# A graph layer on one core: a different split between adjacency and gathered groups, one-hots four batches ahead, the mixer summed in routing

## Chip, cores, metric

One Trainium2 core runs one launch of the whole layer. The metric is the device time of that launch in microseconds, median over the runs; the profile is of one further execution.

## The reference, cut to what matters

x is 6250 nodes by 256 channels, float32; there are 206250 edges (src, dst, weight), sorted by dst, self loops included.

```
xn = layernorm(x)
h  = relu(xn @ w1 + b1); agg[dst] += ew * h[src]; h = relu(bn(agg @ w2 + b2))     # then a second bn and relu
h  = relu(h @ w1' + b1'); agg[dst] += ew * h[src]; h = relu(bn(agg @ w2' + b2'))  # second convolution
gnn = relu(bn(h) + xn)
mix = xn @ M / N + b_out      # M from w_qkv, w_out and the 8 blocks keys.T @ values, keys and values instance-normalised
x = x + gnn + mix
x = x + top-2 of 8 experts over layernorm(x)
```

## The kernel before

The stages run one after the other, each a block of five instruction streams (TensorE, VectorE, ScalarE, GpSimd, SP) with semaphores between them.

**Start stage** (`start_stage`): loads x, norms it, makes h of the first convolution in SBUF (`m.h`, 49 tiles of 128 nodes) and in DRAM (`d.h`), stores the transposed normed x (`d.xT`). It also finds, by comparisons and two rounds of indirect DMAs (`RUNS` = 13 each), the edges of the first `ND` = 3200 destinations, pair by pair, and leaves three numbers of each edge slot in `m.fields`: low part of the source, key, weight.

**Conv stage** (`conv_stage`), twice: building (first convolution) and reloading (second). Both sum the edges in two ways.
- The first 3200 destinations, 25 tiles of 128, by *adjacency*: `out = sum over 49 source tiles of adj_block.T @ m.h`. `apply` (L708 to L722) issues the 49 products. While building, the blocks are made on chip: VectorE makes one-hot matrices of 8 destination pairs at a time (`hot`, L828 to L843: comparison of the key L840, comparison of the low part L841, weight L843), TensorE multiplies them (`make`, L698 to L707), ScalarE copies the result into `adj` (`move`, L650), SP stores it to DRAM for the second convolution (L580). There are `BATCHES` = 8 such batches in a tile. Reloading loads 3136 KB a tile instead.
- All further destinations by *gathered groups* of 512 edges: `GROUPS` = 200 at the end of the edge list. GpSimd gathers 4 x 128 rows of h (L627), VectorE makes a 64-wide selection matrix (`select`, L816), TensorE sums (`group`, L696), VectorE adds the window to `m.agg` (`add`, L825) and copies the indices of the group four further on (`index`, L810). Rows have 4 slots (`SLOTS`): a gather waits for the index copy, the index copy follows the add.

One turn of the loop does one destination tile and `G` = 8 groups; there are `T` = 25 turns. The order inside a turn is written by hand: `HOT_AT`, `BUILD_AT`, `APPLY_AT` say behind which group each batch and each range of blocks stands. At the end of a turn ScalarE copies the sum (L654), TensorE transposes it (L727), VectorE adds it (L849). The one-hot buffers are two, so a batch's comparisons wait until the products two batches before are done.

When reloading, each turn also carries two node tiles of the mixer (`keys_values` L735, ScalarE's copy and squares, VectorE's `variance` and `scale`, `dots` L743).

**Norm stage** (`batch_norm_stage`), twice: `agg @ w2 + b2`, statistics, scale, relu, in chunks of 512 nodes. In the second one TensorE makes the mixer's matrix `w_mix` and then, tile by tile, the bias (a one-row product, L1112) and `xT @ w_mix` (L1114); VectorE adds x (L1194) and SP stores `x_mixed`. Beside it VectorE adds the residual (L1187) and ScalarE applies the last relu (L1146).

**Routing** (`route_stage`): 7 blocks of 7 tiles. ScalarE stages the channel-major gnn output (L1377), TensorE transposes it (`turn_gnn`, L1337), VectorE adds `x_mixed` (L1420), norms twice (L1439), TensorE transposes (L1345) and multiplies for the logits (L1357, L1359), VectorE picks two experts and places, GpSimd scatters rows (L1324). TensorE's order in a block is: `turn_gnn` of the next block, then this block's transposes and logits.

Experts (L1590 on) and the combining stage follow.

## Time and profile before

| | us |
|---|---|
| median of 3 runs | 4411.08 |
| lowest, highest | 4406.98, 4416.02 |
| the profiled execution, own time | 4431.11 |
| its span | 4429.5 |

| engine | busy us | share |
|---|---|---|
| TensorE, products | 3750.2 | 85% |
| TensorE, weight loads | 3439.4 | 78% |
| VectorE | 2180.4 | 49% |
| GpSimd | 1992.2 | 45% |
| ScalarE | 786.3 | 18% |

The building loop runs from about 209 to 1846 us, the reloading loop from 2003 to 3152, the last norm stage from 3169 to 3409, routing to about 3613, the experts to about 4333. In the rows, PE is TensorE's products and PEld its weight loads, DVE is VectorE, ACT ScalarE, POOL GpSimd, SPq a DMA issued by SP. A float32 product shows as two records, so a group of 8 products is x16. Busy times overlap and can't be added across engines.

### The profile page before, as it was taken

What the parts mean: (1) busy time and instruction counts of PE and PEld (TensorE: products, weight loads), DVE (VectorE), ACT (ScalarE), POOL (GpSimd) and SP (SyncE); (2) the same over time, 40 slices, a digit from 0 to 9 for tenths busy, and PEclk for the clock granted to TensorE, in tenths of its full rate; (3) what the DMA queues carried; (4) which work ended last, traced back from release to release, by engine and by line L of the source; (5) the groups of instructions that cost most, each with busy time, mean ns of one, the idle gap of its engine ahead of it and who ended that gap; (6) DMA issues with size and microseconds to landing.
All of it is one profiled execution on the core that took longest, in us unless ns stands there. A gap on an engine that the chain in (4) does not pass through costs nothing. (4 is left out here: it accounts for less than half of the span.)

```text
span 4429.5 us, 70691 instructions
## 1 busy us (share of the span) xinstructions
PE 3750.2 (85%) x22183; PEld 3439.4 (78%) x22184; DVE 2180.4 (49%) x5278; ACT 786.3 (18%) x1404; POOL 1992.2 (45%) x1904
## 2 busy tenths in 40 slices
PE   0589989999998898868999999999868739999891
PEld 0489888888988888637999999999634639999891
DVE  5755455455545545354333333333242755565665
ACT  0210011011001101160111101111130523333331
POOL 2155555554565555206666666666200541111234
PEclk9888988998899999888999999999955559999995
DMA  4433333333333333335545444454312442111136
GB/s 123 135 125 105 116 119 113 109 121 116 106 118 118 111 108 122 128 134 181 184 158 187 158 167 167 160 187 154 111 49 88 142 138 76 59 59 59 54 95 186
DMA packets 247169, 547.79 MB, mean 124 GB/s; under 512 B 47007, under 2 KB 146451, under 8 KB 243515
## 3 DMA queue, kind: packets, MB, share of 16 engines
q0 software_dynamic: 92416, 254.60, 19.6%
q1 hardware_dynamic: 150309, 287.46, 17.9%
q10 hardware_dynamic: 4346, 4.80, 0.4%
q14 instruction: 81, 0.66, 0.0%
q8 instruction: 17, 0.28, 0.0%
HBM read 384.71 MB, written 161.96 MB: 123 GB/s over the span
## 5 line engine op out<-in xcount | busy, mean ns | idle before, releaser
L627 POOL DMA_INDIRECT sb_build_rows<-h,sb_build_idx x800 | 881.9, 1102 | 754.9 <-DVE sb_build_idx L810 552.3
L627 POOL DMA_INDIRECT sb_reload_rows<-h,sb_reload_idx x800 | 771.2, 964 | 506.0 <-DVE sb_reload_idx L810 285.0
L706 PE MATMUL ps_build_made<-sb_build_key_hot,sb_build_low_hot 128*128 128x98 f32 x3200 | 508.5, 329 | 125.8 <-DVE sb_build_key_hot L843 125.6
L706 PEld LDWEIGHTS ps_build_made<-sb_build_key_hot,sb_build_low_hot 128*128 128x128 f32 x3200 | 483.8, 241 | 143.3 <-DVE sb_build_key_hot L843 143.2
L720 PE MATMUL ps_reload_out<-sb_h,sb_reload_adj 128*128 128x256 f32 x2450 | 590.2, 393 | 0.0
L720 PEld LDWEIGHTS ps_reload_out<-sb_h,sb_reload_adj 128*128 128x128 f32 x2450 | 558.6, 304 | 19.0 <-issue 11.7
L720 PE MATMUL ps_build_out<-sb_h,sb_build_adj 128*128 128x256 f32 x2450 | 573.1, 390 | 0.0
L720 PEld LDWEIGHTS ps_build_out<-sb_h,sb_build_adj 128*128 128x128 f32 x2450 | 548.8, 305 | 0.0
L696 PE MATMUL ps_build_part<-sb_build_sel,sb_build_rows 128*128 128x64 f32 x3200 | 434.6, 295 | 40.7 <-DMA sb_build_rows<-h,sb_build_idx 29.1
L696 PEld LDWEIGHTS ps_build_part<-sb_build_sel,sb_build_rows 128*128 128x128 f32 x3200 | 428.2, 213 | 51.7 <-issue 48.2
L696 PEld LDWEIGHTS ps_reload_part<-sb_reload_sel,sb_reload_rows 128*128 128x128 f32 x3200 | 386.4, 193 | 13.0 <-issue 9.4
L696 PE MATMUL ps_reload_part<-sb_reload_sel,sb_reload_rows 128*128 128x64 f32 x3200 | 381.6, 273 | 5.2 <-DVE sb_reload_sel L816 3.8
L825 DVE TENSOR_TENSOR sb_agg<-ps_build_part,sb_agg 128x128 f32 x200 | 58.5, 292 | 523.7 <-PE ps_build_part L696 511.2
L650 ACT ACTIVATE sb_build_adj<-ps_build_made 128x784 f32<-128x784 f32 x200 | 164.8, 824 | 768.6 <-PE ps_build_made L706 768.6
L1697 PE MATMUL ps_ex_out<-sb_ex_w_high,sb_ex_hT_high 128*128 128x256 f32 x832 | 249.3, 300 | 47.0 <-DVE sb_ex_hT_low L1744 47.0
L825 DVE TENSOR_TENSOR sb_agg<-ps_reload_part,sb_agg 128x128 f32 x200 | 58.5, 292 | 452.0 <-PE ps_reload_part L696 435.5
L1686 PE MATMUL ps_ex_hidden<-sb_ex_xT_high,sb_ex_w_high 128*128 128x256 f32 x832 | 238.5, 287 | 20.7 <-DVE sb_ex_w_low L1735 14.1
L816 DVE TENSOR_SCALAR sb_reload_sel<-sb_iota,sb_dst,sb_ew 128x64 f32<-128x64 f32 x804 | 199.9, 329 | 91.5 <-issue 87.9
L841 DVE TENSOR_TENSOR sb_build_low_hot<-sb_fields,sb_iota 128x1024 f32<-128x1024 f32 x200 | 243.8, 1219 | 0.0
L1697 PE MATMUL ps_ex_out<-sb_ex_w_high,sb_ex_hT_low 128*128 128x256 f32 x832 | 241.5, 290 | 0.0
L1697 PE MATMUL ps_ex_out<-sb_ex_w_low,sb_ex_hT_high 128*128 128x256 f32 x832 | 241.5, 290 | 0.0
L1686 PE MATMUL ps_ex_hidden<-sb_ex_xT_high,sb_ex_w_low 128*128 128x256 f32 x832 | 237.8, 286 | 0.0
(316 smaller groups left out, 5234.5 us busy)
## 6 DMA issues: line engine op xcount, KB each, us to landing
adj<-sb_build_adj SPq DMA_DIRECT2D x200, 392.0 KB
sb_reload_adj<-adj SPq DMA_DIRECT2D x25, 3136.0 KB, 12.0
sb_raw<-W POOLq DMA_DIRECT2D x14, 1024.0 KB, 6.9
sb_ex_x<-routed SPq DMA_DIRECT2D x54, 256.0 KB
expert_out<-sb_ex_y SPq DMA_DIRECT2D x52, 256.0 KB, 2.2
sb_build_rows<-h,sb_build_idx POOLq DMA_INDIRECT x800, 2.8
sb_reload_rows<-h,sb_reload_idx POOLq DMA_INDIRECT x800, 2.8
h<-sb_h SPq DMA_DIRECT2D x98, 128.0 KB, 1.7
```

The lines of the kernel that those rows point to most:

```text
L627: pool.indirect_dma_start(rows[:, s, c, :], None, d.h[:, :], bass.IndirectOffsetOnAxis(ap=idx[:, s, c:c + 1], axis=0)).then_inc(gathered[s ...
L650: nc.scalar.activation(to, k.made[:, i % 2, :, 0:PB // 2 * KEYS], ACT.Copy).then_inc(k.moved, 1)
L696: last = nc.tensor.matmul(part[s % 2][:, b, :], rows[:, s, c, b * P:(b + 1) * P], sel[:, s % 2, c, :], start=c == 0, stop=c == GC - 1)
L706: last = nc.tensor.matmul(k.made[:, i % 2, q // (PB // 2), at:at + KEYS], k.low_hot[:, i % 2, q, :], k.key_hot[:, i % 2, q, :], start=True ...
L720: last = nc.tensor.matmul(out, blocks(s)[:, :, i], m.h[:, i, :], start=i == 0, stop=i == NT - 1)
L816: last = nc.vector.tensor_scalar(sel[:, s % 2, c, :], m.iota[:, 0:W], m.dst[:, at], m.ew[:, at], ALU.is_equal, ALU.mult)
L825: nc.vector.tensor_tensor(to, part[j % 2][:, :, :], to, ALU.add).then_inc(added, 1)
L841: nc.vector.tensor_tensor(k.low_hot[:, s, :, :], field(0, P), steps(P), ALU.is_equal).then_inc(k.hit, 1)
L1686: last = nc.tensor.matmul(hidden[:, h, :], w1[still][:, c, h * P:(h + 1) * P], xT[moving][:, c, :], start=c == 0 and k == 0, stop=c == CB ...
L1697: last = nc.tensor.matmul(out[:, a, :], hT[still][:, h, a * P:(a + 1) * P], w2[moving][:, h, :], start=h == 0 and k == 0, stop=h == HB - 1 ...
```

## The change

- **Border.** `G, T` go from 8, 25 to 12, 20: 2560 destinations by adjacency, 240 gathered groups, 12 in each of 20 turns. The edge slots shrink from 1600 to 1280 pairs (`RUNS` 13 to 11), 160 batches for 200, 980 adjacency products for 1225.
- **One-hots ahead.** Four one-hot buffers for two; four batches are made before the loop, and in turn t group j makes batch 4 + j (of the next tile from j = 4 on), between the selection and the add of that group. Keys are kept in bfloat16, weights in float32 (`m.keys`, `m.pair_ew`), ScalarE writes them with two instructions.
- **Blocks.** `APPLY_AT` spreads the 49 blocks over groups 4 to 11, `RELOAD_AT` over groups 0 to 10.
- **Mixer tiles.** Three a turn in 16 turns, one in the next, none in the last three.
- **Mixer sum.** The loop of 49 tiles leaves the second norm stage, with the load of x and the store of `x_mixed`. Routing loads `d.x` and `d.xT` and sums `xT @ w_mix` into the same PSUM tile as the gnn output, which is now brought in by products with the identity. `b_out` is added by ScalarE's staging, which is now two instructions a tile.
- **Loads.** `w1`, `b1c` of the second convolution are loaded in the first norm stage, its `w2` at the start of the second.

```
-G, T = 8, 25
+G, T = 12, 20
-HOT_AT = {0: (0, 1), 1: (2, 3, 4), 2: (5, 6, 7)}
+MIXES = G // SLOTS
+MIXED_TURNS = NT // MIXES // 2 * 2
+AHEAD = 4
 BUILD_AT = {1: (0, 1, 2), 2: (3, 4, 5), 3: (6, 7)}
-APPLY_AT = {4: (0, 13), 5: (13, 25), 6: (25, 37), 7: (37, 49)}
+APPLY_AT = {j: ((j - 4) * NT // (G - 4), (j - 3) * NT // (G - 4)) for j in range(4, G)}
+RELOAD_AT = {j: (j * NT // (G - 1), (j + 1) * NT // (G - 1)) for j in range(G - 1)}
...
-                s = i % 2
+                s = i % AHEAD
...
-                dve.sem_inc(k.built, 2)
+                dve.sem_inc(k.built, AHEAD)
+                for i in range(AHEAD):
+                    hot(0, i)
                 with dve.Fori(0, T) as t:
                     for j in range(G):
                         select(t * G + (j + 1), (j + 1) % SLOTS)
-                        for i in HOT_AT.get(j, ()):
-                            hot(t, i)
+                        if j < BATCHES:
+                            hot(t, AHEAD + j)
                         add(t * G + j, j)
...
+                sp.dma_start(w2[:, :, :], d.cw2[1].rearrange("(c p) n -> p c n", p=P)).then_inc(w2_loaded, 16)
...
-                for t in range(NT):
-                    if t >= 2:
-                        pe.wait_ge(mix_added, t - 1)
-                    nc.tensor.matmul(mixed_psum[:, t % 2, 0:C], m.ones[0:1, :], m.b_out[0:1, :], start=True, stop=False)
-                    for c in range(CB):
-                        last = nc.tensor.matmul(mixed_psum[:, t % 2, 0:C], xT[:, t, c, :], m.w_mix[:, c, :], start=False, stop=c == CB - 1)
-                    last.then_inc(mixed, 1)
...
             def turn(k, s):
+                sp.wait_ge(gnn_turned, k * BT + 2 * BT)
+                load_xT(k + 2, s)
                 store(k, s)
...
-            def turn_gnn(k):
+            def turn_gnn(k, s):
+                pe.wait_ge(xT_loaded[s], (k - s) * 8 + 16)
...
                     for c in range(CB):
-                        last = nc.tensor.transpose(out[:, c * P:(c + 1) * P], gT_tile[:, j, c, :], m.ident[:, :])
+                        nc.tensor.matmul(out, xT[:, s, j, c, :], m.w_mix[:, c, :], start=c == 0, stop=False, skip_group_check=True)
+                    for c in range(CB):
+                        last = nc.tensor.matmul(out[:, c * P:(c + 1) * P], gT_tile[:, j, c, :], m.ident[:, :], start=False,
+                                                stop=c == CB - 1, skip_group_check=True)
...
-                    nc.scalar.activation(gT_tile[:, j, :, :], m.agg[:, :, at], ACT.Copy).then_inc(staged, 1)
+                    for b in range(CB):
+                        last = nc.scalar.activation(gT_tile[:, j, b, :], m.agg[:, b, at], ACT.Identity, bias=m.b_out[:, b:b + 1])
+                    last.then_inc(staged, 1)
```

## Rows read from the trace of the kernel before

**Rows 1.** Windows: stretch, length, busy us (count) per engine, PEclk, DMA share, GB/s
```profile
1001.30:1066.20 64.90, 60.40 (x356) 58.98 (x356) 34.67 (x73) 6.94 (x9) 33.97 (x33) 0.87 0.36 114
1001.30:1036.70 35.40, 30.93 (x194) 29.88 (x194) 29.43 (x48) 6.12 (x8) 12.43 (x10) 0.76 0.32 112
1036.70:1066.20 29.50, 29.48 (x165) 29.10 (x163) 5.24 (x26) 0.82 (x1) 21.54 (x24) 1.00 0.40 117
2500.00:2545.50 45.50, 45.50 (x263) 41.70 (x263) 15.74 (x59) 5.20 (x8) 32.52 (x35) 1.00 0.51 174
3169.00:3221.00 52.00, 50.00 (x129) 24.20 (x130) 17.11 (x30) 17.86 (x33) 0.00 (x0) 0.96 0.38 154
3260.00:3409.00 149.00, 148.27 (x282) 78.62 (x282) 20.50 (x50) 1.54 (x4) 0.00 (x0) 0.50 0.26 82
3515.00:3533.00 18.00, 17.06 (x71) 14.74 (x70) 13.93 (x57) 7.74 (x19) 11.55 (x12) 0.50 0.55 186
```

**Rows 2.** Timeline, one building turn: start us, us, engine, line, operation
```profile
1004.40 0.97 DVE L840 TENSOR_TENSOR sb_build_key_hot<-sb_fields,sb_iota 128x784 f32<-128x784 f32 x1
1005.28 1.22 DVE L841 TENSOR_TENSOR sb_build_low_hot<-sb_fields,sb_iota 128x1024 f32<-128x1024 f32 x1
...
1030.43 1.87 PEld L696 LDWEIGHTS ps_build_part<-sb_build_sel,sb_build_rows 128*128 128x128 f32 x16
...
1032.22 1.87 PEld L706 LDWEIGHTS ps_build_made<-sb_build_key_hot,sb_build_low_hot 128*128 128x128 f32 x16
...
1046.13 5.37 PEld L720 LDWEIGHTS ps_build_out<-sb_h,sb_build_adj 128*128 128x128 f32 x24
...
1067.36 1.99 PE L696 MATMUL ps_build_part<-sb_build_sel,sb_build_rows 128*128 128x64 f32 x16 [0.27 <-issue]
```

**Rows 3.** Timeline, GpSimd's gathers in the same turn
```profile
1011.88 2.98 POOL L627 DMA_INDIRECT sb_build_rows<-h,sb_build_idx  x1 [10.01 <-DVE sb_build_idx L810]
...
1015.16 1.70 POOL L627 DMA_INDIRECT sb_build_rows<-h,sb_build_idx  x1 [0.31 <-issue]
...
1043.53 0.95 POOL L627 DMA_INDIRECT sb_build_rows<-h,sb_build_idx  x1 [0.30 <-issue]
1044.79 0.95 POOL L627 DMA_INDIRECT sb_build_rows<-h,sb_build_idx  x1 [0.30 <-issue]
```

**Rows 4.** Windows, first building turn: GpSimd alone, then L840 alone
```profile
209.29:249.40 40.11, 30.52 (x24) 0.67 0.40 126
209.29:249.40 40.11, 7.47 (x8) 0.67 0.40 126
```

**Rows 5.** Groups by line: busy us, mean ns, idle before and its releasers
```profile
L627 POOL DMA_INDIRECT sb_build_rows<-h,sb_build_idx x800 | 881.9, 1102 | 754.9 <-DVE sb_build_idx L810 552.3 <-issue 202.6
L627 POOL DMA_INDIRECT sb_reload_rows<-h,sb_reload_idx x800 | 771.2, 964 | 506.0 <-DVE sb_reload_idx L810 285.0 <-issue 221.0
```

**Rows 6.** DMA issues: count, median us from issue to landing
```profile
sb_reload_rows<-h,sb_reload_idx POOLq DMA_INDIRECT x800, 2.8
```

**Rows 7.** Timeline, the reloading loop's first gather and last add
```profile
2002.83 0.95 POOL L627 DMA_INDIRECT sb_reload_rows<-h,sb_reload_idx  x1 [143.57 <-DVE sb_reload_idx L810]
...
3151.49 0.42 DVE L849 TENSOR_TENSOR sb_agg<-ps_reload_out,sb_agg 128x256 f32<-128x256 f32 x1
```

**Rows 8.** Timeline, second norm stage
```profile
3245.08 16.46 ACT L1146 ACTIVATE sb_agg<-sb_agg,sb_bn_shift  x26 [2.81 <-DVE sb_agg L1187]
...
3406.60 2.08 PE L1114 MATMUL ps_norm_mixed_psum<-sb_w_mix,sb_norm_xT 128*128 128x256 f32 x4
```

**Rows 9.** Timeline, one routing block
```profile
3515.38 2.26 ACT L1377 ACTIVATE sb_rt_gT_tile<-sb_agg 128x256 f32 x7
3515.93 3.25 PE L1337 MATMUL ps_rt_acc<-sb_ident,sb_rt_gT_tile 128*128 128x128 f32 x14 [0.89 <-ACT sb_rt_gT_tile L1377]
...
3518.97 1.06 PE L1345 MATMUL ps_rt_turned<-sb_ident,sb_rt_xn 128*128 128x128 f32 x4
```

**Rows 10.** Groups by line, start stage
```profile
L222 DVE TENSOR_REDUCE sb_before<-sb_compared 128x1 f32<-128x1024 f32 x13 | 15.9, 1220 | 0.5
```

More of the change, by code:

```diff
@@ L39, with mix_turns, mixes @@
 KEYS = 2 * NT
-RUNS = -(-PAIRS // P)
+RUNS = -(-PAIRS // P) + 1
 RUN = P + 1
 FIRSTS = 1024
-assert FAST * GC <= NCH and SLOTS == 4 and G % SLOTS == 0 and NT % (G - 1) == 0
-HOT_AT = {0: (0, 1), 1: (2, 3, 4), 2: (5, 6, 7)}
-BUILD_AT = {1: (0, 1, 2), 2: (3, 4, 5), 3: (6, 7)}
-APPLY_AT = {4: (0, 13), 5: (13, 25), 6: (25, 37), 7: (37, 49)}
+assert FAST * GC <= NCH and SLOTS == 4 and G % SLOTS == 0
+MIXES = G // SLOTS
+MIXED_TURNS = NT // MIXES // 2 * 2
+AHEAD = 4
+assert BATCHES <= G and BATCHES % AHEAD == 0 and PAIRS + AHEAD * PB <= RUNS * P
+BUILD_AT = {1: (0, 1, 2), 2: (3, 4, 5), 3: (6, 7)}
+APPLY_AT = {j: ((j - 4) * NT // (G - 4), (j - 3) * NT // (G - 4)) for j in range(4, G)}
+RELOAD_AT = {j: (j * NT // (G - 1), (j + 1) * NT // (G - 1)) for j in range(G - 1)}
+def mix_turns(eng, body, looped=MIXED_TURNS):
+    with eng.Fori(0, looped // 2) as i:
+        for s in range(2):
+            body(i * 2 + s, s)
+    for t in range(looped, T):
+        body(t, t % 2)
+def mixes(t, h):
+    return not isinstance(t, int) or t * MIXES + h < NT
 HEADS, DH = 8, 64
@@ L596, in turn @@
                 def turn(t, s):
-                    for h in range(2):
-                        if not isinstance(t, int) or 2 * t + 2 + h < NT:
-                            sp.wait_ge(k.kv_ready, t * 2 + (h + 1))
-                            load_x(t * 2 + (2 + h), h)
-                    sp.wait_ge(out_ready, t + 1)
-                    load_adj(t + 2, s)
-                tiles(sp, turn, count=T - 2)
-                sp.wait_ge(k.kv_ready, 2 * (T - 2) + 1)
-                load_x(NT - 1, 0)
+                    for h in range(MIXES):
+                        if not isinstance(t, int) or t * MIXES + h + 2 < NT:
+                            sp.wait_ge(k.kv_ready, t * MIXES + (h + 1))
+                            load_x(t * MIXES + (h + 2), (s * MIXES + h) % 2)
+                    if not isinstance(t, int) or t + 2 < T:
+                        sp.wait_ge(out_ready, t + 1)
+                        load_adj(t + 2, s)
+                mix_turns(sp, turn, MIXED_TURNS - 2)
             def slow(g):
@@ L679, in body @@
                 def body(t, s):
-                    for h in range(2):
-                        if not isinstance(t, int) or 2 * t + h < NT:
-                            square(t * 2 + h, h)
-                            root(t * 2 + h, h)
+                    for h in range(MIXES):
+                        if mixes(t, h):
+                            square(t * MIXES + h, (s * MIXES + h) % 2)
+                            root(t * MIXES + h, (s * MIXES + h) % 2)
                     copy_out(t)
-                tiles(act, body, count=T)
+                mix_turns(act, body)
         @block.tensor
@@ L740, in dots @@
                 pe.wait_ge(k.scaled, t + 1)
-                ends = is_last(t)
+                ends = isinstance(t, int) and t == NT - 1
                 for b in range(INNER // P):
@@ L763, in body @@
                         group(t * G + j, j)
[L764 to L771 removed]
+                        h = j // SLOTS
+                        if mixes(t, h) and j % SLOTS == 0:
+                            keys_values(t * MIXES + h, (s * MIXES + h) % 2)
+                        if j in RELOAD_AT:
+                            apply(t, s, *RELOAD_AT[j])
+                        if mixes(t, h) and j % SLOTS == SLOTS - 1:
+                            dots(t * MIXES + h, (s * MIXES + h) % 2)
                     turn(t)
[L773 removed]
+                mix_turns(pe, body)
             def slow(g):
@@ L1093, in body @@
                 last.then_inc(product, 1)
+            if mixing:
+                pe.wait_ge(w2_loaded, 16)
             chunks(pe, body)
```

111 lines of the change are left out of this document (43 added, 68 removed).

## The prediction

> **What bounds the kernel now.** I read the slices of the page first (where TensorE is busy and at what clock), then the windows by stage, then one turn of each loop in the timeline, then who waited for whom. [rows 1] give the windows. In a turn of the building loop (64.9 us, 25 turns) TensorE is busy 60.4 us at a granted clock of 0.87; the loss is all in the first 35.4 us, where the clock is 0.76 and VectorE is busy 29.4 us with one-hots; the other 29.5 us run at 1.00 without a gap. A turn of the reloading loop (45.5 us, 25 turns) is TensorE alone, 45.5 of 45.5 us at 1.00. The mixer loop of the last norm stage holds 149 us on TensorE at clock 0.50. The two conv loops and that loop are 64.9 x 25 + 45.5 x 25 + 149 = 2909 of 4429.5 us.
>
> **GpSimd is the engine to watch.** In [rows 3] the gathers start 1.26 us apart (0.96 busy, 0.30 of issue) when nothing holds them. A turn has 8 groups of 4, so 40.3 us: hidden in 64.9, and in 45.5. With 12 groups it is 48 x 1.26 = 60.5 us.
>
> **Part 1, the building loop.** TensorE at full clock needs 1.87 us for a group and for a batch of one-hot products, and 5.37 us for 24 adjacency blocks' records, 0.224 each; the turn-around is 1.2 us, from the last block at 1066.2 to the next turn's group at 1067.4 [rows 1, 2]. New turn: 12 groups + 8 batches = 37.4, 98 records 21.9, turn-around 1.2: 60.5 us. Old work by the same count is 53.0 in 64.9 us. With four batches ahead, batches 0 to 3 lie ready and the gaps in front of the products go; VectorE's batch costs 0.97 + 1.22 [rows 2] and, for the weights (L843, as long as the keys), 0.97 again: 3.2 us, 25 us a turn, now one per group. VectorE's order changes too: the one-hot of a group stands ahead of that group's add, and waits for a product batch; behind it are queued the add and the index copy for which GpSimd waits four groups on. Counted from the landing of the turn's first group of rows: the second lands at 5.0, its sums and the first products end at 8.9, the one-hot at 12.1, add and copy at 12.6; GpSimd is through its three further groups at 15.1 less some 2 us by which it runs ahead of landings (2.8 from issue to landing [rows 6]), 13.1. Just hidden.
>
> GpSimd is 60.5 us plus what VectorE does to it. A gather that starts while a one-hot comparison runs is stretched: 2.98 us in place of 0.96 [rows 3]. The nearest row for a GpSimd that never rests is the first turn: 24 gathers took 30.5 us [rows 4], 7.6 more than 24 x 0.955, beside 8 batches, so 0.94 us per batch. Bounds: 0.6 (mean 1102 against 964 ns over 800 gathers and 200 batches [rows 5] is 0.55, with GpSimd often idle), and 2.0 (the worst single gather, 2.98 - 0.96). I take 0.94, the row with the steady GpSimd. Turn: 60.5 + 8 x 0.94 = 68.0 us, above TensorE's 60.5, which may lose a few us to its clock without showing. The end of the loop: first gather at 209.3 (the window of [rows 4] begins with it) + 960 x 1.26 + 164 x 0.94 + 3 (first index waits behind four extra batches) + 10 (landing, last group, last blocks, copy, transposes) = 1586. Before: 1001.3 + 13 x 64.94 = 1845.5. **-259 us.**
>
> The Trainium skill (SBUF — State Buffer, "SBUF: two separate sides") also has VectorE's two-port operations on one input lock GpSimd out, which would charge the 48 window selections a turn as well. The reloading loop speaks against it: 800 gathers beside as many selections mean 964 ns [rows 5], so selections cost nothing in the sum.
>
> **Part 2, the reloading loop.** Per turn TensorE now has 45.5 us less two mixings; 8 groups, 98 records and transposes are 15.0 + 21.9 + 0.4, so a mixing is 4.1 us. New: 22.4 + 21.9 + 0.4 + 3 x 4.1 = 57.0 us in 16 turns, 44.8 in the last three. GpSimd: 60.5. The bound changes engine. End: first gather 2002.8 [rows 7] + 960 x 1.26 + 8 (a few stretched gathers, as 964 against 955 ns) + 2.8 landing [rows 6] + 2.9 (group, adds) = 3226, before 3151.9 [rows 7]. **+74 us.** Five fewer adjacency loads of SP are hidden before and after (SP's reload queue now has three x loads a turn, each behind its own mixing). If GpSimd were quicker than the rows say, TensorE's 57.0 x 16 + 44.8 x 4 = 1091 us would leave -45 us; nothing in the trace has a gather under 1.25 us.
>
> **Part 3, the mixer leaves the last norm stage.** The loop ends at 3409.1 (3406.6 + 2.1 and the last add), the activations beside it at 3245.1 + 16.5 = 3261.5 [rows 8]: -147.6. With it go 98 DMAs of x on SP, and the landing of the last store, for which the next stage waited. Added: SP loads the second convolution's weights at the stage's start and TensorE waits for them. Each is the landing of one small DMA, 2 to 3 us as [rows 6] has it, and they cancel (bounds -2 and +2). **-148 us.**
>
> **Part 4, the mixer enters routing.** Per tile 4 records of 256 columns and 4 of 128 in place of 2 transposes, ahead of the block's own transposes in TensorE's queue. Now the seven tiles take 3.25 us and end just as the normalised tile is there: the turn starts at 3515.9, the next transposes at 3519.0 [rows 9]. No slack, so all that is added shows. At half clock a 256 record is 2.08/4 = 0.52 [rows 8] and a 128 record 3.25/14 = 0.23 [rows 9]: 3.0 us a tile, 21 us a block, +17.8. At full clock 0.224 and 0.117 (1.87/16): 1.36 a tile, 9.5 a block, +6.3. Routing runs at half now (0.50 over 18 us of a block [rows 1]). The dense products of the norm stage got 0.96 in their window, the mixer loop, with one-row weights and gaps between, 0.50 for 149 us [rows 1]. The new burst is dense, so I take a quarter of its work at half clock and the rest at full: 0.25 x 21 + 0.75 x 9.5 = 12.4 us, +9, less 1 for logits that catch the full clock. First two blocks together +12 (the first xT load, as large as x's, is ahead of x on SP), five others +8: 52, with the two activations per tile (7 whole ones take 2.3 us [rows 9]) below TensorE's pace. **+55 us**, bounds +35 and +125.
>
> The Trainium skill (TensorE: Matmul & The Clock Gate, Part 1) says that a TensorE kept busy goes to full clock. By that the 149 us loop should have risen and did not; for this block it would give the full-clock price, 5 x 6.3 + 12 = +44 in all.
>
> **Part 5, start.** Two of 13 rounds of compare and sum (the sum is 1.22 us [rows 10], the comparison about as much less) and as many slices of the slot arithmetic: **-5 us** (0 to -8).
>
> **Sum.** -259 + 74 - 148 + 55 - 5 = -283. The profiled execution took 4431.1 us (span 4429.5), 0.45% above the median 4411.1; against that median: 4411 - 283 = 4128, which I round to 4130. A measurement here tells 0.2%, about 9 us, from no change.
>
> **Rivals.**
> A. As forecast, own range 4095 to 4170: 0.42.
> B. Routing stays at half clock. For: its 0.50 now, and the mixer loop's. Seven blocks at +17.8: +125, so 4200. 0.20.
> C. The building turn is not GpSimd's 68 but 72: clock dips as now (60.5/0.87 = 69.5) plus the thin slack of 0.5 us at the turn's start, where the index waits behind a one-hot batch that waits for a product. +4 x 20: 4210. 0.17.
> D. The stretching is 0.6 per batch: -0.34 x 164 = -56: 4075. 0.13.
> E. Slower. VectorE and GpSimd fall into step, so that each batch stretches two gathers, the worst and the ordinary one (2.02 + 0.74 = 2.76 us, as at a building turn's start, where GpSimd leaves on the index copied just before). Place: the gathers of groups 0 to 7 of the building turn. (2.76 - 0.94) x 164 = +298: 4428. It decides from 0.94 + 281/164 = 2.65 us per batch. For: today's first gather of a turn is always near the worst. Against: a backlogged GpSimd doesn't leave on the index, and the first turn has 0.94. 0.03.
> Left over, 0.05: mixtures outside these.
> Range: 4065 to 4225 holds A and D, B and most of C. Faster by over 0.2%: 0.96; within: 0.01; slower: 0.03.
>
> **What will show it.** Right: gathers about 1.26 us apart through the whole reloading loop, TensorE waiting there for row DMAs, turns of 60.5 us; building turns of 68 us with TensorE waiting for gathers; the products of L706 with no wait for one-hots; the last norm stage about 95 us long; routing blocks of 22.3 + 8 us. Wrong: GpSimd waiting for indices all through a building turn (C); PEclk 0.5 in routing with blocks near 40 us (B); mean gather above 1.35 us in the building loop (E).

## The result, and the profile of the changed kernel

The changed kernel takes 4257.95 us (median of 4 runs, 4248.57 to 4265.94) against 4409.03 us (4404.23 to 4416.02) for the kernel before on the same chip: a ratio of 0.9655, 95% interval 0.9631 to 0.968. It is 151 us faster; the forecast was 4130 us with a range up to 4225, so the sign was right, and a little over half of the 281 us came.

| | before | after | forecast of the difference | found |
|---|---|---|---|---|
| first gather of the building loop | 209.3 | 200.9 | -5 | -8.4 |
| building loop, first gather to last dense add | 1636.1 | 1506.2 | -259 | -130 |
| from there to the reloading loop's first gather | 157.4 | 161.1 | 0 | +4 |
| reloading loop, first gather to last dense add | 1149.1 | 1218.5 | +74 | +69 |
| from there to the end of the span | 1277.6 | 1171.1 | -148 + 55 | -106.5 |

The column "found" sums to -172, not -151. The profiled execution of before was 22 us longer than the median of its runs, that of after (4259.4) 1.5 us. Where most of the 22 us lay can be seen further down: a kernel with the same order of work in its building loop has 1618.7 us there instead of 1636.1.

These are the windows of the changed kernel: stretch, length, then busy us (count) of PE, PEld, DVE, ACT and POOL, the granted clock, the DMA share and GB/s. They are one building turn, one reloading turn, the start of the last norm stage, the routing stage, and the two loops as wholes.

```profile
884.20:959.00 74.80, 67.11 (x425) 64.56 (x426) 40.21 (x98) 6.97 (x9) 57.76 (x49) 0.91 0.41 129
2300.00:2361.00 61.00, 59.04 (x342) 52.54 (x342) 23.25 (x90) 7.27 (x10) 46.37 (x49) 0.97 0.50 163
3107.00:3159.00 52.00, 49.94 (x128) 24.08 (x128) 17.44 (x32) 17.83 (x33) 0.00 (x0) 0.96 0.34 140
3203.00:3433.00 230.00, 159.15 (x798) 137.57 (x798) 138.69 (x581) 94.67 (x224) 93.83 (x99) 0.68 0.42 144
...
201.00:1707.00 1506.00, 1342.59 (x8400) 1284.85 (x8400) 806.96 (x1953) 139.40 (x180) 1143.97 (x960) 0.90 0.41 126
1868.00:3086.00 1218.00, 1143.36 (x6626) 1026.16 (x6626) 442.11 (x1709) 120.15 (x167) 919.44 (x960) 0.96 0.49 159
```

A building turn was forecast at 68.0 us and takes 74.8. In it TensorE is busy 67 us, and GpSimd's 57.8 busy us with 48 gaps of 0.30 make 72.2: GpSimd hardly rests. The reloading turn, forecast at 60.5, is as forecast: 20 of them take 1218.5 us from the first gather to the last add.

The groups of instructions say what fills GpSimd's time (busy us, mean ns of one | idle time before them, and its releasers). They answer to [rows 5].

```profile
L645 POOL DMA_INDIRECT sb_build_rows<-h,sb_build_idx x960 | 1144.1, 1192 | 374.1 <-issue 280.2 <-DVE sb_build_idx L827 93.8
L645 POOL DMA_INDIRECT sb_reload_rows<-h,sb_reload_idx x960 | 919.4, 958 | 439.0 <-issue 265.5 <-DVE sb_reload_idx L827 173.4
L858 DVE TENSOR_TENSOR sb_build_key_hot<-sb_keys,sb_iota 128x784 f32<-128x784 f32 (+1 forms) x164 | 158.8, 968 | 167.0 <-PE ps_build_made L724 167.0
L714 PE MATMUL ps_build_part<-sb_build_sel,sb_build_rows 128*128 128x64 f32 x3840 | 515.4, 292 | 155.8 <-DMA sb_build_rows<-h,sb_build_idx 137.4 <-DVE sb_build_sel L833 13.5 <-issue 4.4
```

The mean gather of the building loop is 1192 ns where the undisturbed one is 953: 0.239 x 960 = 229 us of stretching, 1.40 us for each of 164 batches; the forecast had 0.94. GpSimd waits 94 us for an index (21 of them before its first gather); the forecast had 3 in the loop. VectorE waits 167 us for a product batch, and TensorE 137 us for rows.

One turn shows how these hang together. First GpSimd and TensorE at the turn's start, in the timeline (start us, us, engine, line, operation, idle time before and its releaser), which answers to [rows 2, 3].

```profile
958.42 0.42 DVE L867 TENSOR_TENSOR sb_agg<-ps_build_out,sb_agg 128x256 f32 x1 [3.80 <-PE ps_build_out L745]
958.41 1.99 PE L714 MATMUL ps_build_part<-sb_build_sel,sb_build_rows 128*128 128x64 f32 x16 [0.23 <-issue]
962.19 3.67 PE L714 MATMUL ps_build_part<-sb_build_sel,sb_build_rows 128*128 128x64 f32 x16 [1.79 <-DMA sb_build_rows<-h,sb_build_idx]
965.65 7.97 PE L724 MATMUL ps_build_made<-sb_build_key_hot,sb_build_low_hot 128*128 128x98 f32 x48
...
969.49 0.97 DVE L858 TENSOR_TENSOR sb_build_key_hot<-sb_keys,sb_iota 128x784 f32<-128x784 f32 x1 [8.95 <-PE ps_build_made L724]
...
972.77 0.29 DVE L842 TENSOR_TENSOR sb_agg<-ps_build_part,sb_agg 128x128 f32 x1
...
973.91 0.95 POOL L645 DMA_INDIRECT sb_build_rows<-h,sb_build_idx  x1 [3.67 <-DVE sb_build_idx L827]
```

TensorE's sum of group 0 starts at 958.41 and takes 1.99 us, so it is done at 960.4. Its add comes at 972.77: the one-hot batch that stands ahead of it in VectorE's queue waits until 969.49 for TensorE's first product batch, which is itself late (it is through 3.8 us after the products' start at 965.65, behind a group of 3.67 us, after TensorE had waited 1.79 us for rows). GpSimd has used up its three further indices and stands still for 3.67 us. The granted clock of the two stretches:

```profile
962.00:974.00 12.00, 11.43 (x64) 11.27 (x64) 4.32 (x9) 1.99 (x3) 6.50 (x8) 0.64 0.41 132
975.00:986.00 11.00, 10.34 (x93) 10.17 (x92) 10.54 (x21) 3.10 (x4) 9.39 (x5) 1.00 0.62 206
```

TensorE begins the turn mostly at the lower of its two clocks and is at full clock from 975 on.

Then the middle of the turn.

```profile
981.76 0.95 POOL L645 DMA_INDIRECT sb_build_rows<-h,sb_build_idx  x1 [0.30 <-issue]
983.01 2.77 POOL L645 DMA_INDIRECT sb_build_rows<-h,sb_build_idx  x1 [0.30 <-issue]
986.08 0.95 POOL L645 DMA_INDIRECT sb_build_rows<-h,sb_build_idx  x1 [0.30 <-issue]
987.34 2.76 POOL L645 DMA_INDIRECT sb_build_rows<-h,sb_build_idx  x1 [0.30 <-issue]
990.41 0.95 POOL L645 DMA_INDIRECT sb_build_rows<-h,sb_build_idx  x1 [0.31 <-issue]
```

```profile
982.85 0.97 DVE L858 TENSOR_TENSOR sb_build_key_hot<-sb_keys,sb_iota 128x784 f32<-128x784 f32 x1
983.74 1.22 DVE L859 TENSOR_TENSOR sb_build_low_hot<-sb_keys,sb_iota 128x1024 f32<-128x1024 f32 x1
985.09 0.98 DVE L861 TENSOR_TENSOR sb_build_key_hot<-sb_build_key_hot,sb_pair_ew 128x784 f32<-128x784 f32 x1
986.01 0.29 DVE L842 TENSOR_TENSOR sb_agg<-ps_build_part,sb_agg 128x128 f32 x1
...
987.17 0.97 DVE L858 TENSOR_TENSOR sb_build_key_hot<-sb_keys,sb_iota 128x784 f32<-128x784 f32 x1
```

The gather of 983.01 starts inside the first comparison and ends at 985.78, 0.82 us after the second has ended (983.74 + 1.22 = 984.96). The next one starts at 986.08, just as the multiplication ends, and is untouched; the one after it starts at 987.34, 0.17 us into the next batch's first comparison (987.17). VectorE is full: select, batch, add and copy take 4.33 us and it starts over. GpSimd's 2.77 + 0.30 + 0.95 + 0.30 = 4.32 us is the same length. The two run in step, two gathers per 4.33 us instead of 3.4, through this stretch, in which VectorE never rests.

### The profile page after: what moved, and what is told of

The parts are those of the page before. It is cut to its first block and busy times, and to the rows that moved or that the text cites. A ratio compares the mean times of both kernels' runs of the same rounds, so it can differ in the third digit from the quotient of the medians.

```text
span 4257.8 us, 70976 instructions
## 1 busy us (share of the span) xinstructions
PE 3519.6 (83%) x21817; PEld 3231.3 (76%) x21818; DVE 2147.8 (50%) x5587; ACT 761.6 (18%) x1412; POOL 2399.1 (56%) x2220
## 5 line engine op out<-in xcount | busy, mean ns | idle before, releaser
L645 POOL DMA_INDIRECT sb_build_rows<-h,sb_build_idx x960 | 1144.1, 1192 | 374.1 <-issue 280.2
L645 POOL DMA_INDIRECT sb_reload_rows<-h,sb_reload_idx x960 | 919.4, 958 | 439.0 <-issue 265.5
L714 PEld LDWEIGHTS ps_reload_part<-sb_reload_sel,sb_reload_rows 128*128 128x128 f32 x3840 | 473.3, 196 | 86.9 <-DMA sb_reload_rows<-h,sb_reload_idx 40.9
L714 PE MATMUL ps_reload_part<-sb_reload_sel,sb_reload_rows 128*128 128x64 f32 x3840 | 470.8, 277 | 69.2 <-DMA sb_reload_rows<-h,sb_reload_idx 66.2
L738 PEld LDWEIGHTS ps_reload_out<-sb_h,sb_reload_adj 128*128 128x128 f32 x1960 | 463.8, 305 | 26.6 <-issue 11.7
L738 PEld LDWEIGHTS ps_build_out<-sb_h,sb_build_adj 128*128 128x128 f32 x1960 | 465.3, 307 | 15.5
L724 PE MATMUL ps_build_made<-sb_build_key_hot,sb_build_low_hot 128*128 128x98 f32 x2560 | 354.6, 305 | 15.9 <-DVE sb_build_key_hot L861 15.9
L724 PEld LDWEIGHTS ps_build_made<-sb_build_key_hot,sb_build_low_hot 128*128 128x128 f32 x2560 | 345.7, 221 | 19.0 <-DVE sb_build_key_hot L861 19.0
L833 DVE TENSOR_SCALAR sb_reload_sel<-sb_iota,sb_dst,sb_ew 128x64 f32<-128x64 f32 x964 | 241.5, 329 | 48.3 <-issue 45.6
L833 DVE TENSOR_SCALAR sb_build_sel<-sb_iota,sb_dst,sb_ew 128x64 f32<-128x64 f32 x964 | 241.4, 330 | 13.7 <-DVE sb_agg L867 13.5
L858 DVE TENSOR_TENSOR sb_build_key_hot<-sb_keys,sb_iota 128x784 f32<-128x784 f32 (+1 forms) x164 | 158.8, 968 | 167.0 <-PE ps_build_made L724 167.0
## 6 DMA issues: line engine op xcount, KB each, us to landing
sb_reload_adj<-adj SPq DMA_DIRECT2D x20, 3136.0 KB, 11.6
```

The source lines that it names most:

```text
L645: pool.indirect_dma_start(rows[:, s, c, :], None, d.h[:, :], bass.IndirectOffsetOnAxis(ap=idx[:, s, c:c + 1], axis=0)).then_inc(gathered[s ...
L714: last = nc.tensor.matmul(part[s % 2][:, b, :], rows[:, s, c, b * P:(b + 1) * P], sel[:, s % 2, c, :], start=c == 0, stop=c == GC - 1)
L724: last = nc.tensor.matmul(k.made[:, i % 2, q // (PB // 2), at:at + KEYS], k.low_hot[:, i % AHEAD, q, :], k.key_hot[:, i % AHEAD, q, :], st ...
L738: last = nc.tensor.matmul(out, blocks(s)[:, :, i], m.h[:, i, :], start=i == 0, stop=i == NT - 1)
L833: last = nc.vector.tensor_scalar(sel[:, s % 2, c, :], m.iota[:, 0:W], m.dst[:, at], m.ew[:, at], ALU.is_equal, ALU.mult)
L858: nc.vector.tensor_tensor(keys, field(1, KEYS), steps(KEYS), ALU.is_equal).then_inc(k.hit, 1)
```

## The experiments

The kernel before and the changed kernel are apart by three things: the mixer, four batches ahead (one per group), and the border. The first two runs split the change along these.

**The mixer alone** (e6): the changed kernel with

```
-G, T = 12, 20
+G, T = 8, 25
...
-RUNS = -(-PAIRS // P) + 1
+RUNS = -(-PAIRS // P)
...
-AHEAD = 4
+AHEAD = 2
+HOT_AT = {0: (0, 1), 1: (2, 3, 4), 2: (5, 6, 7)}
...
-                for i in range(AHEAD):
-                    hot(0, i)
...
-                        if j < BATCHES:
-                            hot(t, AHEAD + j)
+                        for i in HOT_AT.get(j, ()):
+                            hot(t, i)
```

> This is the change with only its mixer part: 8 groups and 25 turns, two one-hot batches ahead and the old placing of the batches, mixer sum in routing. My reading of the two traces puts the norm stage at -148 + 3 and routing at +42 to +44: it should take about 4409 - 101 = 4308 us, build loop 1636 and reload 1149 us as in the kernel before. Rival (the saving of the norm stage is given back in routing, and the whole gain of the change is from the loops): no faster than 4380.

4310.68 us (ratio 0.9771, 0.9755 to 0.9788). Building loop 1618.7 us and reloading loop 1144.6 us, both with the order of before (the keys stay in bfloat16, as in the change); from the reloading loop's last add to the end 4307.3 - 3132.4 = 1174.9 us, 102.7 fewer. Those parts of the change are worth what the forecast said, and a little more. The building loop's 1618.7 us is also 17 us below the profiled execution of before. The medians say that this is not the kernel's gain: they lie 101 us apart, and the start and the part behind the reloading loop give 100.6 of that.

**The old border** (e5), the rest of the change kept:

```
-G, T = 12, 20
+G, T = 8, 25
...
-RUNS = -(-PAIRS // P) + 1
+RUNS = -(-PAIRS // P)
```

> The whole change but for the border: 8 groups and 25 turns, four batches ahead with one batch per group. Theory 1 (each batch stretches gathers by about 1.4 us, and the border makes GpSimd the bound of both loops): GpSimd has 32 x 1.26 + 8 x 1.4 + 3 = 54.5 us a turn, TensorE 53 us at full clock, some 58 with the dips: the building turn falls from 64.9 to 57 to 60, the reloading loop stays at 1149 us; 4308 - 25 x 6 = 4150 to 4200, faster than the whole change (4258). The border is then what costs time. Rival (the border is worth what the smaller number of adjacency tiles says, 5 turns of products less): slower than 4258, about 4300.

4175.6 us (0.9473, 0.9447 to 0.9498). Theory 1's numbers hold: turn 57.6 us, building loop 1456.2. (The reloading loop, 1176.0 us instead of 1149, was not expected; see the last section.) So four batches ahead give 4310.7 - 4175.6 = 135 us, and the border costs 4258.0 - 4175.6 = 82 us as it stands in the change. The forecast never priced the two apart. By its own counts the border had nothing to bring: 25 turns of 53.0 us are 1325, 20 of 68.0 are 1360, and the reloading loop grows by 74. What was lost by it is the subject of the other runs.

**Add and index ahead of the batch** (e1), new border as all that follow unless said:

```
-                        if j < BATCHES:
-                            hot(t, AHEAD + j)
                         add(t * G + j, j)
+                        if j < BATCHES:
+                            hot(t, AHEAD + j)
```

> The whole change, with the building loop's add and index copy put ahead of the group's one-hot batch. Theory 2 (the index for GpSimd's next group stands behind a batch that waits for a product; 2.7 to 3.7 us a turn): the idle time of GpSimd before L645 falls from 94 us to under 30, the turn from 74.8 to about 71.5, the time to 4190 to 4205. Theory 1 alone (stretching is the loss, the order matters not): 4250 to 4265, GpSimd's wait turned into more stretching, mean gather above 1192 ns.

4138.64 us (0.938, 0.9364 to 0.9395), 119 us below the changed kernel by swapping two lines, twice what theory 2 gave. Its turn is 68.8 us. The gatherings' row:

```profile
L645 POOL DMA_INDIRECT sb_build_rows<-h,sb_build_idx x960 | 1051.0, 1095 | 344.7 <-issue 244.0 <-DVE sb_build_idx L827 100.7
```

Theory 2 was right that the order matters and wrong on how: GpSimd's waits for indices did not fall (100.7 us against 93.8). The stretching did: (1095 - 953) x 960 = 136 us, 0.83 per batch. The timeline shows a stretch of it, behind a wait of VectorE for TensorE's sum:

```profile
932.76 0.29 DVE L842 TENSOR_TENSOR sb_agg<-ps_build_part,sb_agg 128x128 f32 x1 [4.59 <-PE ps_build_part L714]
933.13 0.97 DVE L858 TENSOR_TENSOR sb_build_key_hot<-sb_keys,sb_iota 128x784 f32<-128x784 f32 x1
...
937.29 0.29 DVE L842 TENSOR_TENSOR sb_agg<-ps_build_part,sb_agg 128x128 f32 x1
937.65 0.98 DVE L858 TENSOR_TENSOR sb_build_key_hot<-sb_keys,sb_iota 128x784 f32<-128x784 f32 x1
```

```profile
933.51 1.42 POOL L645 DMA_INDIRECT sb_build_rows<-h,sb_build_idx  x1 [0.30 <-DVE sb_build_idx L827]
...
937.75 1.70 POOL L645 DMA_INDIRECT sb_build_rows<-h,sb_build_idx  x1 [0.30 <-DVE sb_build_idx L827]
939.76 0.95 POOL L645 DMA_INDIRECT sb_build_rows<-h,sb_build_idx  x1 [0.30 <-issue]
```

One batch still stretches one gather, and the two engines keep step here too: VectorE's batches start at 933.13, 937.65 and 942.19. But GpSimd gets three gathers through in such a period of 4.5 us, not two, and the stretched one loses 0.75 us, not 1.82. It ends 0.82 us after the first comparison (937.65 + 0.98), where that of 983.01 in the changed kernel waited for the second as well. Over the building loop, of the stretched gathers that began inside a first comparison, 91 of 131 were through after it and 40 after the second; in the changed kernel 8 were and 105. With mean lengths of 1.62 and 2.65 us in e1 this difference is most of the 93 us by which the stretching fell. Why the order decides between the two is not shown.

**The comparisons' numbers in PSUM** (e2): the two comparisons of a batch read `iota` from a free PSUM bank and so have one input in SBUF; the multiplication by the weights still has two.

```
-                    return m.iota[:, 0:width].unsqueeze(1).to_broadcast([P, PB, width])
+                    return k.iota[:, 0:width].unsqueeze(1).to_broadcast([P, PB, width])
...
+                nc.vector.tensor_copy(k.iota[:, 0:P], m.iota[:, :]).then_inc(k.iota_out, 1)
+                dve.wait_ge(k.iota_out, 1)
...
+    k.iota, k.iota_out = ps("iota", [P, NODE_CHUNK]), sem("iota_out")
```

> The whole change, with the row of numbers that the two one-hot comparisons read kept in a free PSUM bank, so that they have one SBUF input; the multiplication by the weights still has two. Theory 1 (what stretches a gather is a VectorE instruction with two SBUF inputs while it runs): of 3.16 us a batch only 0.97 us is left, so stretching falls from 1.4 to about 0.45 us a batch, the turn from 74.8 to 66 to 69 us, the time to 4110 to 4150. Theory 2 or 3 (queue order, TensorE's clock): 4258, unchanged, with a mean gather of about 1190 ns.

4117.51 us (0.9336, 0.9319 to 0.9354). Turn 67.4 us. The comparisons take as long as before (963 and 1212 ns), the gathers do not:

```profile
L645 POOL DMA_INDIRECT sb_build_rows<-h,sb_build_idx x960 | 993.2, 1035 | 377.1 <-issue 277.6 <-DVE sb_build_idx L827 99.5
```

(1035 - 953) x 960 / 164 = 0.48 us per batch; 0.45 was expected. Of 960 gathers 122 are over 1.2 us and none over 2.5; in the changed kernel it was 147 and 101. This is the plainest result of the study: at an unchanged length and order of VectorE's work, the stretching goes with the second SBUF input. What is left comes from the multiplication:

```profile
915.08 0.97 DVE L861 TENSOR_TENSOR sb_build_key_hot<-sb_build_key_hot,sb_pair_ew 128x784 f32<-128x784 f32 x1
...
917.17 0.96 DVE L858 TENSOR_TENSOR sb_build_key_hot<-sb_keys,ps_build_iota 128x784 f32<-128x784 f32 x1
```

```profile
914.12 0.95 POOL L645 DMA_INDIRECT sb_build_rows<-h,sb_build_idx  x1 [0.30 <-issue]
915.38 1.50 POOL L645 DMA_INDIRECT sb_build_rows<-h,sb_build_idx  x1 [0.30 <-issue]
917.18 0.95 POOL L645 DMA_INDIRECT sb_build_rows<-h,sb_build_idx  x1 [0.30 <-issue]
```

The gather of 915.38 ends 0.83 us after the multiplication; that of 917.18, started inside a comparison that reads PSUM, takes 0.95. The Trainium skill (SBUF — State Buffer, "SBUF: two separate sides") says that VectorE and GpSimd share a pair of SBUF ports under an exclusive lock, which a VectorE instruction with two SBUF inputs takes against a GpSimd operation that reads SBUF. The runs agree with it, if the issue of a gather counts as an operation that reads SBUF: 1.40 us of stretching per batch with three such instructions, 0.48 with one.

**Both edits** (e3):

> Both edits together: add and index copy ahead of the one-hot batch, and the comparisons' numbers in PSUM. The two single runs left building turns of 68.8 us (order) and 67.4 us (PSUM) from 74.8. Theory A (both take the same thing away, the stretched gathers; GpSimd's floor of 60.5 us plus 8 x 0.45 us for the multiplications is 64.1 us, and TensorE's 60.5 us): the turn is 64 to 66 us, the time 4117 less 20 x 1.4 to 3.4, 4050 to 4090. Rival (the gains add: 74.8 - 6.0 - 7.4 = 61.4 us a turn): 4000.

4131.76 us (0.9358, 0.9331 to 0.9385): neither theory. The turn is 68.4 us, as with the order alone, though the mean gather is down to 1022 ns. Something else than GpSimd sets it.

**Three gathers of four** (e7), both edits and both loops; left out is the fourth row gather of each group:

```
-                    for c in range(GC):
+                    for c in range(GC - 1):
...
-                        last = nc.tensor.matmul(part[s % 2][:, b, :], rows[:, s, c, b * P:(b + 1) * P], sel[:, s % 2, c, :],
+                        last = nc.tensor.matmul(part[s % 2][:, b, :], rows[:, s, min(c, GC - 2), b * P:(b + 1) * P], sel[:, s % 2, c, :],
```

> Both edits and only three of the four row gathers of a group, in both loops; the fourth product of a group reads the third piece again, so that TensorE and VectorE do the same work. Theory G (GpSimd's pitch bounds the reloading loop): it falls from 1220 to 1091 to 1110 us, TensorE's own time by the turns of before. Rival (TensorE bounds it, at its clock): within 10 us of 1220. The building turn shows TensorE's floor there: 60.5 to 63 us.

4046.76 us in one run. The two loops in windows:

```profile
202.00:1583.00 1381.00, 1292.59 (x8400) 1250.17 (x8400) 824.62 (x1954) 139.38 (x180) 688.74 (x720) 0.92 0.36 115
1744.00:2872.00 1128.00, 1109.22 (x6626) 1007.39 (x6626) 437.94 (x1707) 120.16 (x167) 690.87 (x720) 0.99 0.43 143
```

The reloading loop falls by 90 us, to 1129: GpSimd does bound it in the changed kernel; TensorE's own time there is near 1129, 19 us above the upper end expected. The building loop does not move (1381 us against 1382 with all gathers): with the add first, the turn of 68.3 us is not GpSimd's but TensorE's, with its waits for VectorE in it. The timeline names the wait:

```profile
919.28 1.98 PE L724 MATMUL ps_build_made<-sb_build_key_hot,sb_build_low_hot 128*128 128x98 f32 x16
923.30 3.11 PE L724 MATMUL ps_build_made<-sb_build_key_hot,sb_build_low_hot 128*128 128x98 f32 x16 [2.04 <-DVE sb_build_key_hot L861]
926.20 3.56 PE L714 MATMUL ps_build_part<-sb_build_sel,sb_build_rows 128*128 128x64 f32 x16
```

```profile
919.67 0.29 DVE L842 TENSOR_TENSOR sb_agg<-ps_build_part,sb_agg 128x128 f32 x1 [0.79 <-PE ps_build_part L714]
...
922.27 0.97 DVE L861 TENSOR_TENSOR sb_build_key_hot<-sb_build_key_hot,sb_pair_ew 128x784 f32<-128x784 f32 x1
```

The last batch's one-hots are late by 2.04 us. VectorE waited 0.79 us for the sum of the group ahead of them and had their batch behind that add; from 905.95 to this wait it had not rested. After the wait, the work that took 1.98 us takes 3.11, and the group behind it 3.56. The windows before and after say at what clock: 1.00, then 0.56 for the next 11.7 us.

```profile
904.00:919.00 15.00, 14.06 (x126) 13.90 (x126) 12.52 (x25) 4.94 (x6) 7.96 (x9) 1.00 0.56 194
923.30:935.00 11.70, 11.70 (x49) 10.73 (x50) 5.51 (x13) 0.82 (x1) 3.85 (x4) 0.56 0.33 111
```

Four batches ahead are not enough when every add goes first.

**The same on the changed kernel** (e8), three gathers in the building loop alone, no other edit; left out is the fourth gather of its groups:

> The changed kernel as it is, but only three of the four row gathers of a group in the building loop (the fourth product of a group reads the third piece again, so TensorE and VectorE do the same work). Theory G (GpSimd with its stretched gathers bounds the changed building loop): GpSimd has 36 x 1.26 + 11 us, the turn falls from 74.8 to TensorE's 65 to 69 us, the time to 4065 to 4145. Rival (VectorE's 4.33 us per batch or TensorE's clock bound it): turn 73 to 75 us, 4225 to 4258.

4066.82 us in one run; turn 64.9 us, 1311.6 us for the loop. Here it does fall, by 195 us: the changed kernel's building loop is bound by GpSimd, and with the batch first TensorE can do a turn in 65 us.

**One group later** (e4), to tell apart the turn's start and the step of VectorE with GpSimd:

```
-                        if j < BATCHES:
-                            hot(t, AHEAD + j)
+                        if 1 <= j <= BATCHES:
+                            hot(t, AHEAD + j - 1)
```

> The whole change, with the one-hot batches in groups 1 to 8 of a turn instead of 0 to 7; in each the batch still stands ahead of the add and the index copy. It tells the two losses of the order apart. Theory P (only the turn's start is at fault: the first add and index stand behind a batch that waits for the first product): turn 69 to 70 us as with the add first, 4140 to 4160. Theory L (the order batch-then-add leaves VectorE no rest, and one gather in two is stretched to 2.8 us as long as batches last): only GpSimd's wait at the start goes, turn 71.5 to 73 us, mean gather still 1170 to 1195 ns, 4190 to 4225.

4230.77 us (0.9586, 0.9562 to 0.9611). Theory L holds in kind: turn 73.0 us, the wait for indices down from 93.8 to 40.6 us. The mean gather, 1217 ns or 1.54 us per batch, and the time lie above its ranges. What the turn's start gave back (53 us of waits) went by half into more stretching (1168.6 against 1144.1 us), so that 27 us are left. The stretched gathers of the batch-then-add order are the larger part.

**The old border with both edits** (e10):

> As the run with both edits, but with the old border of 8 groups and 25 turns. Theory A (with the old border GpSimd has slack, 40.3 us and 3.6 us of stretching in a turn of 57.6 us that TensorE sets): the edits give little, a turn of 56 to 57.5 us, a time of 4130 to 4175, and the new border, with both edits, is 60 to 100 us better. Rival (stretched gathers cost the old border as much as the new one): turn near 52 us, 4040, and the new border is worth nothing.

4223.77 us (0.9565, 0.9541 to 0.959), 48 us slower than the old border without them. Both theories are wrong. The mean gather is 975 ns, and the turn has risen to 59.8 us: TensorE waits 48.9 us for one-hots (10.4 without the edits). That is the cost of adding first, which e7 named, and the shorter gathers bring nothing against it: GpSimd waits some 500 us for indices in this loop.

These runs together suggest an order: the add of group 0 ahead of its batch, so that the index is not behind the products' wait, and the batch first everywhere else, so that TensorE's one-hots are early; and the comparisons from PSUM, so that GpSimd does not pay for it.

**Only the first add ahead** (e12), with the numbers in PSUM:

```
+                        if j == 0:
+                            add(t * G, 0)
                         if j < BATCHES:
                             hot(t, AHEAD + j)
-                        add(t * G + j, j)
+                        if j > 0:
+                            add(t * G + j, j)
```

> The comparisons' numbers in PSUM, and the add ahead of the batch in the first group of a turn alone. In the run with PSUM alone GpSimd still idles some 3.7 us at each turn's start, for an index behind the add of group 0, which stands behind a batch that waits for the first product; in the run with both edits this cover was paid with batches that come late for TensorE. Theory S (only the first add is to be moved): turn 64.5 to 66 us, 4060 to 4090. Rival (TensorE's clock and its waits set 67.4 us by themselves): 4105 to 4125, no gain.

4082.05 us (0.924, 0.9216 to 0.9265): theory S. Turn 65.95 us.

```profile
L645 POOL DMA_INDIRECT sb_build_rows<-h,sb_build_idx x960 | 995.6, 1037 | 347.2 <-issue 275.5 <-DVE sb_build_idx L827 71.8
```

**Products spread out** (e11: numbers in PSUM; e13: the same with the first add ahead):

```
-BUILD_AT = {1: (0, 1, 2), 2: (3, 4, 5), 3: (6, 7)}
+BUILD_AT = {1: (0, 1), 2: (2, 3), 3: (4, 5), 4: (6, 7)}
-APPLY_AT = {j: ((j - 4) * NT // (G - 4), (j - 3) * NT // (G - 4)) for j in range(4, G)}
+APPLY_AT = {j: ((j - 5) * NT // (G - 5), (j - 4) * NT // (G - 5)) for j in range(5, G)}
```

> The comparisons' numbers in PSUM, the eight product batches two to a group in groups 1 to 4 instead of three, three, two in groups 1 to 3, and the adjacency blocks in groups 5 to 11 instead of 4 to 11. Theory (TensorE's waits for one-hots and GpSimd's wait at the turn's start both come from three batches in one go): turn 65 to 66.5 us, 4065 to 4095. Rival (TensorE's work is only moved, and the last groups, 5.1 us each, are now slower than GpSimd's 5.04): 4115 to 4140.

> The edits of the two runs before together. If each takes away its own wait: turn 64 to 65 us, at GpSimd's floor of 64.1, 4045 to 4065. If they take away the same one: as the better of the two.

4132.32 us (0.9364, 0.9338 to 0.9389) and 4129.82 us (0.9362, 0.9336 to 0.9388), turns of 68.4 and 68.1 us. e11 lies in its rival's range, e13 in neither of its two. TensorE no longer waits for one-hots, but 76 and 59 us for window selections (L833), which stand behind a batch in VectorE's queue; the wait has changed its name.

**The border under the best order** (e14: e12 with 8 groups and 25 turns; e15: e12 once more):

> The old border of 8 groups and 25 turns with the edits of the best run (the comparisons' numbers in PSUM, the add ahead of the batch in the first group alone). Theory A (with the old border TensorE sets the turn, 57.6 us in the run without the edits, since GpSimd has 40 us of work in it; the new border pays once gathers are not stretched): turn 56 to 58 us, 4150 to 4190, 70 to 110 us above the best run with the new border. Rival (the border costs some 80 us in any case): about 4000, below the best run with the new border.

> The best kernel so far once more, beside the old border: 4075 to 4090 us, building turns of 66 us.

4115.58 us (0.9324, 0.9308 to 0.9341) against 4083.49 us (0.9254, 0.924 to 0.9268). Once the gathers are hardly stretched, the new border is 32 us better: 64 us in the building loop (1394.4 against 1330.4), 38 given back in the reloading loop (1180.1 against 1217.9), the rest in the start. It is less than theory A's 70 to 110, because the old border gained from the edits too (turn 55.2, not 56 to 58); the rival's 4000 is further off. The first comparison had the border at a cost of 82 us: that was its price only in the order in which the change puts VectorE's work. Even 32 us flatters it: the reloading loops of e5 and e14 hold a loss of 31 to 36 us that e6, with the same border, does not have (last section), and without that the two borders would be about equal. The building loop's gain is then spent in the reloading loop, which the border makes GpSimd's.

The kernel of e12 is the fastest here: some 175 us below the changed one, 330 below the one before.

## Why the prediction was wrong

**Part 1, the building loop: this step failed.** Forecast from its first gather to its last dense add 1377 us, measured 1506.2, +129 us. Its terms:

- *Stretching, the term that failed first.* Forecast 164 x 0.94 = 154 us, measured 229: +75 us. 0.94 was read from [rows 4], the first turn of before, as the row with a GpSimd that never rests. That was the wrong likeness. The price goes with the order of VectorE's work: in the changed kernel one batch per group, ahead of the add, fills VectorE for eight groups on end, and the two engines run in step, one gather of 2.77 us in every 4.33. In the kernel before, of 71 stretched gathers that began inside a first comparison one waited for the second as well, in the changed kernel 105 of 113. The 2.98 us of [rows 3] is a gather that began 0.05 us ahead of the first comparison. Rival E had the mechanism (in step) and a wrong price: it gave each batch a bad gather and an ordinary one, 2.76 us, but a second gather does not fall on the multiplication; the price of a batch in step is 2.77 - 0.95 = 1.82, and the mean over all batches 1.40. With the order swapped (e1) the stretching is 0.83 per batch and the turn 68.8 us, close to the 0.94 and 68.0 of the forecast. That nearness is luck in part: e7 shows for the kernel with both edits that such a turn is not GpSimd's.
- *The index that was "just hidden".* The prediction put the add and index copy at 12.6 us after the landing and GpSimd's need at 13.1. Measured inside the loop: 73 us of waits for indices against the 3 in the sum, +70 us, about 3.5 a turn. The price in rival C (4 us a turn) was right and the sentence "just hidden" wrong: it took TensorE's second group and first batch of products at full clock, and after the turn-around they run at the lower one (3.67 us for the group and 3.8 for the batch, where it had 1.87 for each). A slack of 0.5 us worked out at full clock behind a wait is no slack.
- *Pitch*: 953 ns and 0.292 us of issue, 1.245 a gather, where the sum had 1.26: -15 us. *Tail*: 9.2 us, 10 forecast.

**The base.** The differences were worked out against the profiled execution (4431.1 us), while the new building loop was built up from a pitch, not from a difference. The part of before that a longer execution had lengthened was then counted as gain, and the sum taken off the median: some 20 us too many. With e6's 1618.7 us for the old building loop the forecast would have been 17 us higher.

**Part 2, the reloading loop: right.** +69 us for +74. The mean gather is 958 ns, turns take 60.4 us for 60.5, and TensorE waits 66.2 us for rows. That GpSimd bounds it was tested (e7): a quarter fewer gathers, 90 us less. The TensorE time given for a quick GpSimd, 1091, is nearer 1129.

**Parts 3 and 4, the mixer: right.** From the reloading loop's last add to routing's first instruction 261.6 us have become 112.9, -149 for -148. Routing and all behind it take 42 us more, for +55 (whose listed terms add up to 52). The burst of seven tiles takes 10.9 to 12.3 us in the seven blocks, 11.6 on average, where the forecast had 12.4, and the later blocks lie 27.6 us apart where it had 22.3 + 8. In the block of 3251.64 TensorE has no gap; the granted clock is 0.50 for 6.0 us and 1.00 for the rest, with a tile every 2.7 us and then every 1.31:

```profile
3251.64:3257.64 6.00, 6.00 (x18) 5.19 (x19) 5.75 (x23) 3.30 (x12) 2.35 (x3) 0.50 0.07 25
3257.64:3263.98 6.34, 6.34 (x41) 5.85 (x41) 4.44 (x18) 0.00 (x0) 4.82 (x6) 1.00 0.85 256
```

```profile
3251.64 2.07 PE L1340 MATMUL ps_rt_acc<-sb_w_mix,sb_rt_xT 128*128 128x256 f32 x4
...
3259.89 1.03 PE L1340 MATMUL ps_rt_acc<-sb_w_mix,sb_rt_xT 128*128 128x256 f32 x4
3260.76 0.61 PE L1342 MATMUL ps_rt_acc<-sb_ident,sb_rt_gT_tile 128*128 128x128 f32 x4
```

Rival B (half clock throughout, 0.20) did not happen. The Trainium skill's rule of a busy TensorE (TensorE: Matmul & The Clock Gate, Part 1) gave +44 for routing, found were +42; the second of these rows goes its way, while the mixer loop of before, at 0.50 for 149 us [rows 1], did not.

**Part 5, start**: -8.4 us for -5.

**The rivals.** A (0.42) failed with its stretching. C (0.17) was the right mechanism for half of the miss, and E (0.03), at two thirds of its price, for the other half; the time lies above both A and C because they came together: 4128 + 75 + 70 - 15 - 1 in the building loop, + 20 from the base, - 18 elsewhere = 4259. The range had each rival alone and not their sum. Both have to do with the batch's place ahead of the add: at the turn's start it puts the index behind a product, and in the groups after it the gathers are stretched longest.

**The chances**: the sign was right, with 0.96.

## What to carry to other kernels

When a GpSimd that issues gathers becomes the bound, look in VectorE's queue for instructions with two SBUF inputs: their price on GpSimd is not their own length but hangs on the order around them (0.64 us per batch in e6, 0.83 in e1, 1.40 in the changed kernel, 1.54 in e4, for the same three instructions); moving one broadcast operand to PSUM took 140 us off this kernel at no cost to VectorE. Inside one engine's queue, put what a bound engine waits for (here an index copy) ahead of work that waits for a third engine, but only at the place where it is late: doing so in all groups made TensorE late in turn. A slack worked out at full clock right behind a wait is to be worked out at the lower clock too, and two rivals that spring from the same line of code belong in the range together.

## What was not expected of the hardware

**A stretched gather ends 0.83 us after the VectorE instruction.** In every kernel here the gathers of the building loop over 1.2 us end 0.82 to 0.83 us (10th to 90th percentile, over 147, 122 and 136 such gathers in the changed kernel, e2 and e1, and 104 in the kernel before) after a VectorE instruction with two SBUF inputs has ended. In the changed kernel a gather that starts inside the first comparison mostly waits for the second as well: from 983.01 to 984.96 it stands, 1.95 us, and 0.82 later it is done. In the kernel before and in e1 most such gathers wait for the first alone (70 of 71, 91 of 131), though the second follows as closely there. What decides it is open. The same section of the Trainium skill's page SBUF — State Buffer says that whichever comes second blocks fully until the first has finished; the 0.83 us, nearly the 0.95 of a whole gather, fits with that.

**A reloading loop that is slower with the same code.** With the old border, the reloading loop takes 1144.6 us in e6, and 1176.0 to 1184.5 us in e5, e10 and e14, which differ from e6 only in the building loop's part. Every second turn, the second copy of the unrolled body, takes 47.5 to 50.8 us, apart from the last, where the first copy takes 45.3 and the second in e6 45.3 to 46.2. Of the loop's adds, VectorE's idle time put down to issue is 56.7 us in e5 and 15.4 in e6:

```profile
L842 DVE TENSOR_TENSOR sb_agg<-ps_reload_part,sb_agg 128x128 f32 x200 | 58.4, 292 | 493.3 <-PE ps_reload_part L714 436.6 <-issue 56.7
```

The cause was not tried and stays open; only the second copy of the body has it. If it is no part of what the comparisons are about, it means that four batches ahead are worth some 30 us more than the 135 us measured, and the new border as much less than the two comparisons (-82 and +32 us) say.
